# A vision tower of four batches on one core: the order of work within a lap is rewritten, and the attention steps change their buffers and places

## The diff under test

Every engine's `iteration` is put in another order; the arithmetic is the same.

- For batches 0 to 2, steps 9, 11 and 13 write their probabilities into two new buffers (`INNER`, in VR), and the other steps into the two old ones (PR). From step 10 to 14 a step's exponentials wait for the values of two steps back, where they waited for the step just before. `HID`, the hidden activations of the feed-forward part, lies in the same half of VR, so step 9 first waits for its last use, and the write of `VT` in a later lap waits for step 13's values.
- Steps 14 and 15 of batch a are no longer done between the rank counts, but in the next lap (there the batch is called c), or at the start of the tail. Step 13 now comes behind the rank counts and step 12 behind the gate rows.
- The pooling, its statistics and the first norm of batch n move on VectorE ahead of and around `qk_low`, from places among the maxima; the turned x, the tanh layer and the energies move on TensorE and ScalarE with them. `VTN` and `HT` get another home (VR) for this. `mix` is split into `differ` and `mix_k`.
- The k, v and r projections come ahead of hidden pieces 8 to 11 on TensorE, where they came behind them. The first recurrence steps move among the maxima, and all steps of the recurrence now stand ahead of `gates` and `rank`. Attention steps 0 to 2 go between hidden pieces 9 to 11.

The diff, cut:

```diff
@@ -176,7 +176,7 @@
         GT = [KBT[:, 0:NT // 2, 0:C], KBT[:, NT // 2:NT, 0:C]]
         HID = VR[:, 0, :, :].rearrange("p c t -> p (c t)").rearrange("p (f t) -> p f t", t=TQ // 2)
-        VTN = KB[:, :, :].rearrange("p a t -> p (a t)").rearrange("p (t c) -> p t c", c=C)
+        VTN = VR[:, 1, :, :].rearrange("p a t -> p (a t)").rearrange("p (t c) -> p t c", c=C)
...
-        HT = MB[:, 0, :]
+        HT = VR[:, 1, 0, :]
...
-        EARLY = [PR[:, 0, :, :], PR[:, 1, :, :]]
-        LATE = [VR[:, i, c, :].rearrange("p (i n) -> p i n", n=CAP) for i in range(2) for c in range(CH)]
-        SLOTS = [EARLY, EARLY, EARLY, LATE]
+        INNER = [VR[:, 0, c, :].rearrange("p (i n) -> p i n", n=CAP) for c in range(CH)]
+        LATE = INNER + [VR[:, 1, c, :].rearrange("p (i n) -> p i n", n=CAP) for c in range(CH)]
+        def slot(a, n):
+            step = n // 2
+            if a == B - 1:
+                return LATE[n % 4]
+            return INNER[n % 2] if step in (9, 11, 13) else PR[:, n % 2, :, :]
+        def slot_before(a, step):
+            if a == B - 1:
+                return step - 2 if step > 1 else None
+            if step in (0, 9):
+                return None
+            return step - 2 if 10 <= step <= 14 else step - 1
...
@@ -756,25 +770,33 @@
             def some_scores(a, first, end):
                 if a is not None:
-                    for i in range(first, end):
+                    for i in range(max(first, 0), end):
                         query_scores(a, i)
             def iteration(b, a, c, n):
                 output(b)
-                if c is not None:
-                    sums(c)
+                attend(c, 14, 15)
                 norm2(b, 0)
                 if c is not None:
-                    inverse_sums(c)
+                    values(c, NG * KT - 1)
+                    sums(c)
                 norm2(b, 1)
                 if c is not None:
+                    inverse_sums(c)
+                hidden(b, 0)
+                if n is not None:
+                    turn_x(n)
+                hidden(b, 1)
+                if c is not None:
                     head_output(c)
-                hidden(b, 0)
-                hidden(b, 1)
+                if n is not None:
+                    tanh_layer(n)
                 if a is not None:
                     kept(a)
                 hidden(b, 2)
                 hidden(b, 3)
+                if n is not None:
+                    energies(n)
                 if a is not None:
                     own_values(a, 0)
                     own_values(a, 1)
...
+                hidden(b, 8)
+                some_scores(a, 22, 24)
+                for u in range(9, 12):
+                    hidden(b, u)
+                    some_scores(a, 24 + 2 * (u - 9), 26 + 2 * (u - 9))
+                    attend(a, u - 9)
                 kv = banks.claim(eng, b, ("kv", 2))
                 hidden_products(b, 2, kv, 0)
-                attend(a, 0)
+                some_scores(a, 30, 32)
+                attend(a, 3)
                 hidden_products(b, 2, kv, 1)
                 if a is not None:
                     maxima_rows(a, 1)
-                attend(a, 1)
+                attend(a, 4)
                 for u in range(12, 16):
                     hidden(b, u)
-                    attend(a, u - 10)
+                    if u < 15:
+                        attend(a, u - 7)
                 kv = banks.claim(eng, b, ("kv", 3))
                 hidden_products(b, 3, kv, 0)
-                attend(a, 6)
+                attend(a, 8)
                 hidden_products(b, 3, kv, 1)
-                attend(a, *range(7, 14))
+                attend(a, 9, 10, 11)
                 gate_rows(b)
+                attend(a, 12)
                 counts = rank_clear(b)
                 for i in range(NT // 2):
                     rank_counts(b, counts, 2 * i)
                     rank_counts(b, counts, 2 * i + 1)
-                    if i < 2:
-                        attend(a, 14 + i)
-                if a is not None:
-                    values(a, NG * KT - 1)
+                attend(a, 13)
             def tail(c, a):
+                attend(c, 14, 15)
+                values(c, NG * KT - 1)
                 sums(c)
                 inverse_sums(c)
                 head_output(c)
@@ -1046,14 +1055,16 @@
                 act.activation(MHL[:, 0, :], src[0:8, :], ACT.Copy).then_inc(s_mh[0], 1)
...
             def exps(a, step):
-                back = len(SLOTS[a]) // 2
+                last = slot_before(a, step)
+                if a < B - 1 and step == 9:
+                    banks.ready(eng, a + 1, ("kv", 3))
                 for n in range(2):
                     src = pairs.ready(eng, a, ("exp", 2 * step + n))
-                    if step >= back:
-                        eng.wait_ge(s_pv[0], upto(a, s_pv, 2 * (step - back) + n + 1))
-                    act.activation(SLOTS[a][(2 * step + n) % len(SLOTS[a])], src, ACT.Exp, scale=0.25)\
-                       .then_inc(s_p[0], 1)
+                    if last is not None:
+                        eng.wait_ge(s_pv[0], upto(a, s_pv, 2 * last + n + 1))
+                    act.activation(slot(a, 2 * step + n), src, ACT.Exp, scale=0.25).then_inc(s_p[0], 1)
...
@@ -1421,6 +1425,9 @@
                 eng.wait_ge(s_rs2[0], upto(b, s_rs2, q + 1))
                 shift(SH2[:, lo:hi], MV2[:, lo:hi, 0], RS2[:, lo:hi], s_sh2)
                 eng.wait_ge(s_sh2[0], upto(b, s_sh2, q + 1))
+                if b >= 2:
+                    eng.wait_ge(s_pv[0], upto(b - 2, s_pv, 28))
                 apply_norm(range(lo, hi), VT, XA, RS2, SH2, s_xn2)
             def mix2(b, q):
...
@@ -1562,6 +1569,11 @@
                 if n is not None:
                     wkv(n, d, steps)
+            def prepare(n, *stages):
+                if n is not None:
+                    for stage in stages:
+                        stage(n)
             def iteration(b, a, c, n):
                 norm2_add(b, 0)
                 norm2_add(b, 1)
@@ -1570,84 +1582,80 @@
                 norm2_add(b, 3)
                 norm2_shift(b, 0)
                 norm2_stats(b, 1)
+                norm2_shift(b, 1)
                 if c is not None:
                     inverse_sums(c)
-                norm2_shift(b, 1)
                 mix2(b, 0)
+                mix2(b, 1)
+                mix2_r(b)
                 if c is not None:
                     normalise(c)
-                mix2(b, 1)
-                mix2_r(b)
                 if b == 0:
                     eng.wait_ge(s_w[0], ALL_LOADED)
                     dve.tensor_copy(KBT[:, :, C + 1:C + 2].bitcast(U32), MARK[:, 1:1 + NT].unsqueeze(2))\
                        .then_inc(s_id[0], 1)
+                if n is not None:
+                    pooling(n)
+                    pooled(n, range(4))
+                    pooled(n, range(4, 8))
+                    pooled_stats(n)
                 if a is not None:
                     qk_low(a, 0)
+                prepare(n, norm_scales, norm_tokens)
+                if a is not None:
+                    qk_low(a, 1)
                 ffn_gate(b, 0)
-                if a is not None:
-                    qk_low(a, 1)
                 ffn_gate(b, 1)
                 ffn(b, 0)
-                if n is not None:
-                    pooling(n)
-                all_maxima(a, 0, 2)
-                if n is not None:
-                    pooled(n, range(4))
-                all_maxima(a, 2, 5)
-                if n is not None:
-                    pooled(n, range(4, 8))
-                    pooled_stats(n)
-                all_maxima(a, 5, 9)
-                if n is not None:
-                    norm_scales(n)
-                    norm_tokens(n)
-                all_maxima(a, 9, 12)
+                all_maxima(a, 0, 4)
+                prepare(n, differ)
+                all_maxima(a, 4, 6)
+                prepare(n, mix_k)
+                all_maxima(a, 6, 8)
+                prepare(n, mix_v)
+                all_maxima(a, 8, 10)
+                prepare(n, mix_r)
                 ffn(b, 1)
+                all_maxima(a, 10, 12)
                 router(b, 0)
                 all_maxima(a, 12, 14)
-                if n is not None:
-                    mix(n)
+                recur(n, 0, 0, 1)
...
                 ffn(b, 3)
                 router(b, 1)
-                recur(n, 1, 10)
+                recur(n, 1, 16)
                 router_scales(b, 1)
                 router_logits(b, 1)
-                recur(n, 1, 11, 12)
+                recur(n, 1, 17)
                 gates(b)
-                recur(n, 1, 13, 14, 15)
-                recur(n, 1, 16)
-                rank(b, range(2))
-                recur(n, 1, 17)
-                rank(b, range(2, NT))
+                rank(b, range(NT))
                 rank_out(b)
                 if n is not None:
                     residual(n)
```

(111 more changed lines are left out.)

36 lines of the change are left out of this document (14 added, 22 removed).

## What the kernel has to compute

```python
# x: (4, 1, 1024, 256) f32; every array is float32
def tok(x):                      # pooling over an axis of length 1 per token
    energy = tanh(x @ W1 + b1) @ W2 + b2
    return (x * softmax(energy, axis=1)[..., None]).sum(axis=1)

def attn(x):                     # RWKV block; shift moves the tokens by one
    xn = layer_norm(x, ln1_g, ln1_b); xx = shift(xn)
    k, v, r = (mix(xn, xx, m) @ W.T for m, W in ((mix_k, Wk), (mix_v, Wv), (mix_r, Wr)))
    x = x + (sigmoid(r) * wkv(time_decay, time_first, k, v)) @ Wo.T   # wkv: a scan over 1024 tokens
    xn2 = layer_norm(x, ln2_g, ln2_b); xx2 = shift(xn2)
    kf = square(relu(mix(xn2, xx2, ffn_mix_k) @ Wk_ffn.T))            # 256 -> 1024
    return x + sigmoid(mix(xn2, xx2, ffn_mix_r) @ Wr_ffn.T) * (kf @ Wv_ffn.T)

def ffn(x):                      # attention on the 512 of 1024 tokens with the highest gate
    gate = sigmoid(x @ Wg); idx = top_k(gate, 512)
    q, k, v = x[idx] @ Wq, x[idx] @ Wk, x[idx] @ Wv                   # 16 heads of 16
    o = softmax(q @ k.T / 4) @ v @ Wo
    return zeros.at[idx].set(o * gate[idx])

h = tok(x)
h = h + attn(layernorm(h))
h = h + ffn(layernorm(h))
```

## Where the time went without the edit

| | before |
|---|---|
| median of 3 runs | 1112.8 us |
| the profiled execution's own time | 1113.78 us |
| its span | 1111.5 us |
| mean granted TensorE clock (share of 2.4 GHz) | 0.822 |
| TensorE busy (PE) | 833.1 us, 75% |
| VectorE busy (DVE) | 629.0 us, 57% |
| ScalarE busy (ACT) | 456.0 us, 41% |
| share of the chain of waits: PE, issue, DVE, ACT | 36%, 30%, 21%, 6% |

### Its profile

One profiled execution on the slowest core, in us unless ns is written; L12 is line 12 of the kernel. 1 busy time (PEld: TensorE's weight loads), 2 busy tenths in 40 slices (PEclk: granted clock), 3 DMA queues, 4 the chain that ended last, 5 costly groups with the idle time before them and its releaser, 6 DMA issues.

```text
span 1111.5 us, 10011 instructions
## 1 busy us (share of the span) xinstructions
PE 833.1 (75%) x3684; PEld 508.0 (46%) x3684; DVE 629.0 (57%) x1098; ACT 456.0 (41%) x575; POOL 96.6 (9%) x103
## 2 busy tenths in 40 slices
PE   3631898915876889868977889868798688687785
PEld 2311685704653635425754645415665454253223
DVE  2686548787425798767224698757323752326511
ACT  2242374521453326752354326842353126423371
POOL 0100001003000000003200100003200000050002
PEclk9775899966888889867988889858897879896598
DMA  7000000011000000011100000001100000030001
GB/s 270 0 1 0 1 1 19 1 41 36 20 1 0 19 3 3 20 39 39 20 0 1 19 3 3 3 17 39 15 5 1 21 3 19 1 58 1 2 4 19
DMA packets 19806, 21.27 MB, mean 19 GB/s; under 512 B 4269, under 2 KB 17319, under 8 KB 19504
## 3 DMA queue, kind: packets, MB, share of 16 engines
q1 hardware_dynamic: 15920, 16.42, 4.7%
q0 software_dynamic: 3840, 4.22, 2.3%
HBM read 11.96 MB, written 10.78 MB: 20 GB/s over the span
## 4 chain that ended last, share of the span: by engine, by line
PE 36%; issue 30%; DVE 21%; ACT 6%; POOL 4%; DMA 1%; SPq 0%; DVEq 0%; POOLq 0%; ACTq 0%
PE PA L616 8%; DVE NM L1527 6%; PE PA L624 6%; PE PA L579 3%; PE PC L643 2%; PE PA L603 2%; PE PC L746 2%; POOL kept_d L442 2%; PE PO L713 2%; DVE STATS L1237 2%; PE PC L678 2%; PE PC L529 1%; PE PC L698 1%; PE PC L667 1%; PE PA L653 1%
## 5 line engine op out<-in xcount | busy, mean ns | idle before, releaser
L1527 DVE TENSOR_REDUCE NM<-PC 128x2 f32<-128x1024 f32 x128 | 148.9, 1213 | 67.9 <-PE PC L678 67.7
L616 PE MATMUL PA<-MA,WKF 128*128 128x256 f32 x512 | 144.0, 438 | 1.2 <-DVE MA L1443 1.2
L1055 ACT ACTIVATE PR<-PC 128x1024 f32<-128x1024 f32 x96 | 93.0, 1021 | 98.9 <-PE PO L713 70.1
L616 PEld LDWEIGHTS PA<-MA,WKF 128*128 128x128 f32 x512 | 109.0, 221 | 37.8 <-issue 18.4
L624 PE MATMUL PA<-WVF,VR 128*128 128x256 f32 x512 | 121.7, 395 | 0.0
L624 PEld LDWEIGHTS PA<-WVF,VR 128*128 128x128 f32 x512 | 99.8, 198 | 24.0 <-issue 7.6
L678 PE MATMUL PC<-KS,QS 64*128 64x512 f32 x256 | 71.9, 598 | 38.5 <-DVE NM L1527 31.7
L698 PE MATMUL PC<-QS,KS 64*128 64x512 f32 x256 | 66.3, 558 | 35.2 <-ACT PR L1055 30.1
L1004 ACT ACTIVATE VR<-PA 128x512 f32<-128x512 f32 x64 | 38.3, 598 | 130.1 <-PE PA L616 130.1
L909 ACT ACTIVATE XN<-PA,VEC 128x512 f32<-128x512 f32 x32 | 23.9, 776 | 114.3 <-PE PA L512 113.7
L698 PEld LDWEIGHTS PC<-QS,KS 64*128 64x128 f32 x256 | 26.5, 217 | 94.1 <-ACT PR L1055 53.8
(11 more groups left out here) (173 smaller groups left out, 1354.5 us busy)
## 6 DMA issues: line engine op xcount, KB each, us to landing
HXS<-in_x SPq DMA_DIRECT2D x4, 1024.0 KB, 5.7
out_tokens<-XA SPq DMA_DIRECT2D x8, 512.0 KB, 3.0
SEL<-kept_d SPq DMA_DIRECT2D x4, 512.0 KB, 3.7
WKF<-in_w_kf SPq DMA_DIRECT2D x1, 1024.0 KB, 7.2
WVF<-in_w_vf SPq DMA_DIRECT2D x1, 1024.0 KB, 9.4
WK<-in_w_k SPq DMA_DIRECT2D x2, 256.0 KB, 6.9
WV<-in_w_v SPq DMA_DIRECT2D x2, 256.0 KB, 7.1
WO<-in_w_o SPq DMA_DIRECT2D x1, 512.0 KB, 10.1
```

The source lines that it names most:

```text
L616: m = pe.matmul(dst[:, C * i:C * i + C], WKF[:, c, P * f:P * f + P], MA[:, c, at:at + TQ // 2], start=c == 0, stop=c == CH - 1)
L1055: act.activation(SLOTS[a][(2 * step + n) % len(SLOTS[a])], src, ACT.Exp, scale=0.25)\
L1527: dve.tensor_reduce(NM[:, t, 2 * j:2 * j + 2], src, AX.X, ALU.max, negate=True).then_inc(s_nm[0], 1)
```

## Forecast, written ahead of the run

In a full lap TensorE was taken to bound first, VectorE among the maxima, a TensorE-ScalarE circle late. Gains of 43 us (12, 12, 6, 4, 4, 5) less about 11 us of losses gave 1081 us, range 1050 to 1108 us.

## Timing with the edit

Change in run time: -3.4%.

The changed kernel takes 1075.53 us (median of 4 runs, 1074.15 to 1077.14), the kernel before 1113.95 us beside it. The ratio is 0.9657, with a 95% interval of 0.9636 to 0.9677: 3.4% faster. The profiled execution has a span of 1072.0 us, against 1111.5 us.

What follows compares the result with a forecast made beforehand.

Steps and rivals of the forecast that it cites:

- The circle of scores, exponentials and values: Late attention steps of a lap: four buffers cut each step from 4.74 to 3.64 us, some 5.5 us a lap.
- The clock: Late in the lap: if TensorE, idle less, is granted the full clock, up to 14 us go.
- Steps 14 and 15 out of the ranking: Some 9 us leave the ranking, only part fits into gaps of the next lap: 4 us more.
- Lap 0: Projections no longer wait for four hidden pieces, 7.51 us on the chain: 5 us less taken.
- The early preparation in laps 1 and 2: VectorE work moves from the full window into the empty one, where TensorE idles 4.3 us: 4 us less each lap.
- The way to the other side: Prepared batch delays next lap's feed-forward and attention some 15 us, clock stays 0.50: about 1130 us; chance of slower 0.11.
- Lap 3 and the waits at the rings: Lap 3: 6 us less; separately, about 11 us lost to fixed-order ring waits and ranking with fewer fillers.

## Looking back

### Why the prediction was right, and where it was not

The forecast was 1081 us, 1050 to 1108, and 1075.53 us were measured. The main cause of the gain is that the late part of laps 1 to 3, the stretch from the last gating of the feed-forward product to the ranks, no longer alternates between TensorE and ScalarE and has fewer attention steps in it: it was 38 to 39 us long and is now 25 us. Two edits do that. The first adds two probability buffers for attention steps 9, 11 and 13, so that exponentials run beside the values of the step before. The second, the late order, puts the gate rows ahead of step 12 and the rank counts ahead of step 13, and moves steps 14 and 15 into the next lap. The buffers alone took the kernel from 1114.32 to 1093.78 us, 20.5 us less; the late order alone took it to 1102.38 us, 11.9 us less; both together took it to 1084.77 us, so they make 29.6 us of the 38.4 us. The buffers are the largest single part when taken alone, but taken out of the changed kernel they cost only 11.9 us (1087.46 us). The other 9 us are a balance: against the kernel with these two edits, laps 0, 1 and 2 of the changed kernel are 11.3, 3.2 and 4.1 us shorter and lap 3 is 9.5 us longer.

- **The circle of scores, exponentials and values.** The prediction said that a late attention step, whose exponentials wait for the values of the step before, falls from 4.74 us to 3.64 us with more buffers: 5.5 us a lap, or up to 14 us if the clock rose. The mechanism was right: with the buffers alone the five steps from step 8 to step 13 of lap 2 took 17.4 us and not 23.7, and the late parts of laps 1 to 3 were 6.6, 7.7 and 8.5 us shorter. In lap 3, where the clock was 0.87 before and 0.84 with the buffers, the same five steps took 10.5 us and not 18.0, so the overlap does it there and not the clock. In the changed kernel the gain came in another place. Put back to two buffers, it had late parts only 1.3 to 1.6 us longer, because the gate rows and the rank counts stand between the last steps; most of the rest came behind the turn of the lap and in the tail, which was 4.7 us longer with two buffers.
- **The clock.** It rose in part. Over the late part of lap 2 it was 0.54 before (719 to 758 us) and 0.73 with the buffers alone (713 to 745 us); with the changed kernel's two buffers put back it was 0.59 there, and in the changed kernel 0.74, where the same 131 matmuls took 14.64 us and not 16.65. What TensorE did before the clock fell is seen in lap 2 before: it was busy for 10.00 us of 10 at a clock of 1.00 up to 708 us, then for 7.05 of 10, and the clock was 0.50 from 718 us. The Trainium skill, "TensorE: Matmul & The Clock Gate", section "What's actually happening", says that the clock gate is set by how busy TensorE has been of late; the trace agrees here (7.05 us of 10 busy, and 0.50 behind it). In lap 2 of the changed kernel the low clock stands behind another gap: ScalarE, in its fixed order, waits ahead of step 10 at the recurrence's last exponential (2.80 us) and at that of the gate logits (2.88 us), TensorE is idle for 6.36 us, and the clock is 0.50 from 702 to 707 us. No run moved these two waits.
- **Steps 14 and 15 out of the ranking.** Predicted were about 4 us a lap kept of 9. Right in size: with the late order alone each late part was some 10 us shorter, but laps 2 and 3 were about 3 us longer ahead of it and the tail 12.3 us longer, and the whole gained 12 us or 4 us for each of three laps. The prediction had no term for the tail. In the changed kernel the tail is 8.4 us longer than before: its query and key products stand on TensorE behind the finished attention of the batch before, and they start 26.2 us after the last ranks (925.2 to 951.38 us), where it was 18.7 us (973.1 to 991.76 us).
- **Lap 0.** This step failed. The prediction gave 5 us to projections that no longer wait for four hidden pieces of the feed-forward part, 7.51 us on the chain of waits. Lap 0 gained 12.2 us, and not by that: with the projections alone put first in lap 0, on top of the late order and buffers, it got 5.5 us longer. TensorE waited 4.97 us for the mixed inputs, so the projection started only 2.91 us earlier, and VectorE later waited 8.71 us for the feed-forward product that had been put off. The chain of waits had named the hidden pieces because they were the last work ahead of the projections in TensorE's order; the projections' inputs came less than 3 us before these were done. In the changed kernel the normalised tokens of the next batch come 19.2 us earlier (151.24 us and not 170.43), and the recurrence starts 12.2 us earlier. That points to VectorE's preparation as what had held it back; the preparation was not run by itself, so this is argued and not shown.
- **The early preparation in laps 1 and 2.** Predicted were 4 us each, to be found where VectorE was full. The laps of the changed kernel are 3.2 and 4.1 us shorter than with late order and buffers alone (226.0 and 238.6 against 229.2 and 242.7). The sizes agree, but only 0.8 and 2.1 us of them lie ahead of the late parts, and the moved attention steps and projections are within the same difference. So this agreement is not evidence for the mechanism. The way to the other side that the prediction named, a prepared batch that delays the next lap's feed-forward start and attention by some 15 us a lap, did not come: laps 1 and 2 are 0.8 and 1.3 us shorter than before ahead of their late parts.
- **Lap 3 and the waits at the rings.** Predicted were 6 us for lap 3, and 7.0 were measured, but as two larger numbers, so the agreement is luck. Late order and buffers alone made lap 3 16.5 us shorter (214.7 to 198.2). The rest of the change then made it 9.5 us longer. With attention steps 0 to 8 of this lap put back behind the maxima, lap 3 took 194.4 us and the kernel 1061.82 us. These are waits at a ring that is taken in a fixed order, as the prediction had them in its 11 us of losses; it had named no place for them.

By terms: laps 1 to 3 were forecast at 38 us less and gave 35.7; lap 0 at 5 us and gave 12.2. Against it the prediction set 11 us for new waits at the rings and a ranking with fewer fillers; 9.5 us came in lap 3 (already within the 35.7), and 8.4 us in the tail, where the prediction had not looked. So 47.9 us of gains and 8.4 us of losses stand against 43 and 11 us in the sum. That the total came within 6 us of the forecast is in part luck: lap 0 gave more by another cause, and the losses that the prediction set down stand in for a tail that it did not see.

### What to carry to other kernels

Where two engines hand work to and fro in a fixed order, measure the period of one turn and compare it with the sum on the busier engine: 4.74 against 3.64 us said here what two more buffers would give to steps that stand back to back, and a run with the buffers alone confirmed it (17.4 us for five steps, 3.5 us each). Where other work stands between the steps, as the ranking does in the changed kernel, the same comparison says little: there the buffers shortened the late parts by 1.3 to 1.6 us. Work moved out of a lap must be followed into the next lap and into the tail: 30 us gained in the ranking were 12 us in the end. And an interleaving that is made for a full lap should be looked at in the laps where a part of the work is missing: attention steps between the maxima cost 13 us in the one lap that had no batch to prepare. Whether they cost anything in the laps that had one was not tested.

### What the runs showed that was not expected

- Putting independent work first can lengthen a lap: four hidden pieces (7.5 us) behind the projections in lap 0 cost 5.5 us. VectorE waited 8.71 us, and not 1.80, for the product that needs them, and the first projection, behind 4.97 us of idle TensorE, took 8.58 us at a clock of 0.83 and not 7.03 us at 1.00.
- The buffers are worth 20.5 us in the order of before, 17.6 us with the late order, and 11.9 us in the changed kernel; the same edit has no single price, and it does not act in the same place. Alone it shortens the late parts by 22.8 us in sum; in the changed kernel by 4.2 us, and most of the rest comes behind the turns.
- The changed kernel is not the best order found: with attention steps 0 to 8 of lap 3 put back behind the maxima it took 1061.82 us, 13.7 us less.
